# The front of an embedding and state-space kernel as one unrolled block: text tables by 0/1 products, taps, tree and norm between the batches, rows kept in SBUF

## The diff under test

- The front is one block without loops: the eight batches are written out, and taps, text tree and norm are placed between their halves.
- The 120 gathers of table rows and the tables in DRAM are gone. The ids of all 616 tokens are gathered (10 indirect transfers), turned, stored, broadcast to all partitions as bf16 (15 x 640 each), compared with the partition's number, and the resulting 0/1 rows are multiplied with the tables, each split into three bf16 parts.
- The means of the tree's norms are taken out of the weights beforehand (centred W_bin), the powers of GpSimd are replaced by VectorE's inverse root.
- h (now hh) and ut are allocated outside both functions; the rows are normalised from SBUF as the batches come (`normed`), the reload of hh is gone, the copies to h1 are stored batch by batch. The second load hl stays, behind the stores.
- The preparation of later weights moves behind the convolution's loop.

```diff
-def stage_front(nc, t, w, h1d, krev_d):
+def stage_front(nc, t, w, hh, ut, h_out, kr_stored, h1d, krev_d):
 # SyncE
-                with sp.Fori(0, B // 2) as it:
-                    for k in range(2):
-                        for u in range(2):
-                            sp.wait_ge(y_done[k], it * 2 + 1)
-                            sp.dma_start(x[u * C:(u + 1) * C, k], xv[it * 2 + k, u]).then_inc(s_x[k], 16)
+                load_x(0)
...
+                load_x(1)
+                sp.wait_ge(idt_ok, 2)
+                sp.dma_start(id_d, idt[:]).then_inc(s_idt, 16)
+                sp.wait_ge(s_idt, 16)
+                sp.dma_start(bc, rows(id_d.rearrange("j k -> (j k)"), P)).then_inc(s_bc, 16)
+                sp.wait_ge(w_zero, 3)
+                sp.wait_ge(y_done, 2)
+                load_x(2)
+                head_weights()
+                sp.wait_ge(y_done, 4)
+                load_x(3)
+                layer_weights()
+                store_h(0)
...
+                sp.wait_ge(y_done, 12)
+                load_x(7)
+                sp.wait_ge(op_done, 2)
                 for dst, n in ((cosb, "c_cos"), (sinb, "c_sin")):
...
                 sp.wait_ge(kr_ok, 1)
                 sp.dma_start(krev_d, kr[:]).then_inc(kr_stored, 16)
 # TensorE
+                half(2, 0)
+                turn(1)
+                half(2, 1)
+                pe.wait_ge(tab_ok, 2)
+                pe.wait_ge(oh_ok, 3)
+                for bank in (2, 3, 4):
...
+                                    pe.matmul(ex[D * c:D * c + D, bank, 0:n], tabs[:, k, v, e, :], pick(oh, 2 * c + e, 4), start=(e == 0 and v == 0 and k == 0), stop=False, skip_group_check=True)
...
+                half(3, 0)
+                turn(2)
+                half(3, 1)
+                pe.wait_ge(inv_ok, 1)
                 for c in range(NC2):
...
+                half(4, 0)
+                turn(3)
+                half(4, 1)
 # then products of the operators, level 2, half(5), level 2 turned, half(6), level 3, half(7)
+                pe.wait_ge(ev_ok, 1)
+                pe.wait_ge(s_tab, 64)
+                taps_pair(0)
+                turn(7)
+                taps_pair(1)
 # GpSimd
-                for b in range(B):
-                    for j in range(4):
-                        pool.indirect_dma_start(gl[:, b, j, :], None, tl_d, ...).then_inc(s_gath, 16)
-                        pool.indirect_dma_start(gr[:, b, j, :], None, tr_d, ...).then_inc(s_gath, 16)
-                    for j in range(NOP):
-                        pool.indirect_dma_start(go[:, b, j, :], None, to_d, ...).then_inc(s_gath, 16)
+                for a in range(TT):
+                    pool.indirect_dma_start(idn[:, a, 0:NLEAF], None, t["L0_txt_leaf_ids"], ...).then_inc(s_rows, 16)
+                    pool.indirect_dma_start(idn[:, a, NLEAF:NL], None, t["L0_txt_op_ids"], ...).then_inc(s_rows, 16)
 # VectorE
+                def normed(a0, a1, b0, b1):
+                    n, m = (a1 - a0) * (b1 - b0), b1 - b0
+                    src, dst = h[:, a0:a1, b0:b1, :], ut[:, :, 2 + a0:2 + a1, b0:b1].rearrange("p d a b -> p a b d")
...
+                    one(red(row(0).rearrange("p (a b) -> p a b", b=m), src, AX.X, ALU.add))
+                    one(ts(row(1), row(0), -1.0 / D, None, ALU.mult))
+                    one(op(cut(hc), src, bcast(row(1)...), ALU.add))
+                    one(op(hq[:, 0:n], hc[:, 0:n], hc[:, 0:n], ALU.mult))
+                    one(red(row(0), hq[:, 0:n], AX.X, ALU.add))
+                    one(ts(row(2), row(0), 1.0 / D, EPS, ALU.mult, ALU.add))
+                    inverse_root(nc, ch, row(3), row(2), row(1))
+                    one(op(dst, cut(hc), bcast(row(3)...), ALU.mult))
+                ts(oh0, leaves, vid[:, 0:1], None, ALU.is_equal).then_inc(oh_ok, 1)
+                ts(oh1, leaves, vid[:, 1:2], None, ALU.is_equal).then_inc(oh_ok, 1)
+                ts(oho, oho, vid[0:NOPS, 0:1], None, ALU.is_equal).then_inc(oh_ok, 1)
 # the convolution's function
-def stage_ssm(nc, t, w, h1d, krev_d, h2d):
+def stage_ssm(nc, t, w, hh, ut, h1_out, h1d, krev_d, h2d):
-                    sp.dma_start(hh[:].rearrange("p (a b) d -> p b a d", b=B)[:, b], h1d[b].rearrange("(a p) d -> p a d", p=P)).then_inc(s_h, 16)
-                act.wait_ge(s_h, 16 * B)
+                act.wait_ge(h1_out, 16 * (B + 1))
                 for b in range(B):
                     act.dma_start(grp(hl, b), view(h1d, b)).then_inc(s_hl, 16)
-                v.wait_ge(s_h, 16 * B)
-                ch.step(red(stat[:, 0], hh[:], AX.X, ALU.add))
...
-                ch.step(tt(ut[:, :, 2:2 + NA, :]..., hh[:]..., bcast(stat[:, 3]..., D), ALU.mult))
                 v.wait_ge(s_hl, 16 * B)
                 v.wait_ge(mh_ok, 2)
                 with v.Fori(0, D // (2 * HC)) as it:
```

## The program it belongs to

```python
# B=8, C=64, T=128, V=64, D=64, NP=16 patches; L = V*NP + 77 = 1101 rows a batch
xf  = rfft(patches(x, 16, stride 8, edge pad), norm='ortho')       # 9 frequencies x 64 channels
img = concat(xf.real, xf.imag) @ W.T                               # (8, 1024, 64)

h = LN(comp_emb[leaf_ids]) * gamma + beta                          # 8 leaves of each of 2048 structures
while h.shape[1] > 1:                                              # 3 levels of a binary tree
    cat = concat(op_emb[op_ids[level]], h[:, 0::2], h[:, 1::2])
    h = LN(cat @ W_bin + b_bin) * gamma + beta
txt = where(x_txt > 1, h[:, 0][x_txt], 0)                          # (8, 77, 64)

h = concat(img, txt)
K = ifft(dplr_spectrum(Lambda, P, Q, B, C, step)).real             # taps of a 1101-long causal convolution
u = layernorm(h)
h = h + LN(gelu(gelu(conv(u, K) + D*u) @ W_fc.T + b_fc) + u) * ln_g + ln_b
out = h + ffn(layernorm(h))                                        # 4 heads, 4 experts: not touched
```

## Baseline

| | before |
|---|---|
| time, median of 3 | 1988.82 us (1974.7 to 1992.1) |
| profiled execution, time / span | 1981.13 us / 1979.3 us |
| PE busy, share of the span | 1451.5 us, 73% |
| DVE / ACT / POOL busy | 890.1 / 726.0 / 549.6 us |
| bytes moved by DMA | 142.69 MB |
| granted clock of TensorE, mean | 0.79 |

### One profiled run, no edit

How to read it: one execution, slowest core, us unless ns; L and a number is a source line. 1 busy time by engine, 2 the same in 40 slices (tenths; PEclk the granted TensorE clock), 3 DMA queues, 4 the chain that set the end, 5 groups by cost and what they waited for, 6 DMA issues and landing times.

```text
span 1979.3 us, 33568 instructions
## 1 busy us (share of the span) xinstructions
PE 1451.5 (73%) x11700; PEld 717.9 (36%) x11700; DVE 890.1 (45%) x1710; ACT 726.0 (37%) x841; POOL 549.6 (28%) x755
## 2 busy tenths in 40 slices
PE   6730455207998239988988988978988988998963
PEld 5300232107995104433333433433333433433321
DVE  1000144554226573544654554464564463473343
ACT  0000000000122005656456456456456455456640
POOL 3677200101103403223223213223223223213331
PEclk9855677558995558989879789789889888788985
DMA  6502571086840245043044034025026035017000
GB/s 111 100 16 37 95 174 15 0 228 213 299 167 12 66 81 74 10 96 58 10 90 70 10 86 73 10 66 94 10 63 97 3 70 96 1 47 115 1 13 7
DMA packets 147148, 142.69 MB, mean 72 GB/s; under 512 B 85097, under 2 KB 112273, under 8 KB 146975
## 3 DMA queue, kind: packets, MB, share of 16 engines
q1 hardware_dynamic: 127934, 133.51, 31.4%
q10 hardware_dynamic: 14720, 4.87, 1.2%
q0 software_dynamic: 4352, 2.43, 0.8%
HBM read 110.57 MB, written 25.44 MB: 69 GB/s over the span
## 4 chain that ended last, share of the span: by engine, by line
PE 36%; DVE 12%; issue 5%; DMA 4%; POOL 4%; ACT 2%; SPq 2%; DVEq 0%; POOLq 0%; ACTq 0%
PE b_pso L1737 11%; PE b_pss L1713 10%; POOL b_stat L1848 3%; PE b_psm L1764 3%; DMA qk_parts_b<-b_qs 2%; PE b_psm L1781 2%; ACT b_pb L1829 2%; PE b_psm L1793 2%; DMA b_qop<-bound_part 2%; PE b_psm L1776 2%; PE b_psm L1696 1%; PE b_psm L1773 1%; DVE b_rq L1971 1%; PE b_psm L1798 1%; SPq L1651 1%
## 5 line engine op out<-in xcount | busy, mean ns | idle before, releaser
L1829 ACT ACTIVATE b_pb<-b_pss 128x1024 f32<-128x1024 f32 (+2 forms) x736 | 667.6, 937 | 575.3 <-PE b_pss L1713 440.8
L1867 POOL TENSOR_SCALAR_AFFINE_SELECT b_pb<-b_pb 128x256 f32<-128x256 f32 (+1 forms) x544 | 231.9, 444 | 837.1 <-ACT b_pb L1829 832.8
L1737 PE MATMUL b_pso<-b_pb,b_vop 128*32 128x77 f32 (+4 forms) x5376 | 406.6, 417 | 29.0 <-POOL b_pb L1867 27.4
L1713 PE MATMUL b_pss<-b_qop,b_kop 97*128 97x512 bf16 (+3 forms) x1536 | 374.3, 362 | 52.2 <-issue 43.9
L1713 PEld LDWEIGHTS b_pss<-b_qop,b_kop 97*128 97x128 bf16 x1536 | 126.6, 107 | 284.4 <-ACT b_pb L1829 133.1
L1737 PEld LDWEIGHTS b_pso<-b_pb,b_vop 128*32 128x32 f32 x5376 | 121.8, 120 | 229.7 <-issue 141.5
L714 PE MATMUL psc<-tz,ub 128*32 128x128 f32 x2304 | 127.7, 277 | 37.7 <-DVE ub L828 37.7
L714 PEld LDWEIGHTS psc<-tz,ub 128*32 128x32 f32 x2304 | 127.0, 110 | 38.3 <-issue 37.8
L2052 DVE TENSOR_TENSOR b_ofm<-b_pso,b_mk 128x512 f32<-128x512 f32 (+1 forms) x96 | 51.8, 539 | 191.1 <-PE b_pso L1737 188.3
L1848 POOL TENSOR_TENSOR b_stat<-b_stat,b_mh 128x18 f32<-128x18 f32 x34 | 108.9, 3220 | 38.8 <-DVE b_stat L2123 27.3
L1764 PEld LDWEIGHTS b_psm<-w_mixer,b_ofm 128*128 128x128 f32 (+1 forms) x576 | 81.0, 215 | 94.3 <-issue 74.1
(11 more groups left out here) (326 smaller groups left out, 1578.3 us busy)
## 6 DMA issues: line engine op xcount, KB each, us to landing
tz<-taps SPq DMA_DIRECT2D x64, 576.0 KB, 4.5
b_qop<-qk_parts_b SPq DMA_DIRECT2D x192, 144.0 KB
stream<-in_x SPq DMA_DIRECT2D x16, 1024.0 KB
qk_parts_b<-b_qs SPq DMA_DIRECT2D x16, 864.0 KB, 5.3
b_kop<-qk_parts_b SPq DMA_DIRECT2D x192, 36.0 KB
b_mk<-b_mskf SPq DMA_DIRECT2D x128, 36.0 KB, 3.8
qk_parts_b<-b_ks SPq DMA_DIRECT2D x8, 432.0 KB, 3.9
h<-h ACTq DMA_DIRECT2D x9, 256.0 KB, 4.1
```

The source lines that it names most:

```text
L1713: mm = pe.matmul(pss[:, u % 2, b, col:col + w], lhs, qop[:, n, e, q0:q0 + w], start=True, stop=True, skip_group_check=True)
L1737: mm = pe.matmul(pso[VW * ee:VW * (ee + 1), (3 * n + x) % 2, q0 - QT * x:q0 - QT * x + w], vop[0:r, j, n, :], pb[0:r, slot_, b, cc:cc + w] ...
L1829: nc.scalar.activation(pb[:, s % PB, 0:nb, 0:w], pss[:, s % 2, 0:nb, 0:w], ACT.Exp, scale=float(HD) ** 0.5).then_inc(exped, 1)
L1867: ins = pool.affine_select(out=v_, in_=v_, compare_op=ALU.is_ge, fill=0.0, base=0, pattern=pat, channel_multiplier=-1)
```

## Timing with the edit

Change in run time: -12.4%.

The kernel after takes 1743.91 us (median of 4, 1732.8 to 1746.65) beside 1990.46 us for the kernel before on the same runs: ratio 0.8757, 95% interval 0.8686 to 0.8827, so 246.6 us less. The profiled executions took 1732.8 and 1981.13 us. The forecast was 1765 us with a range of 1730 to 1805.

The account below looks back on a forecast made before the run. Neither TensorE nor DMA was taken to bound the stretch before the convolution, where matmuls crawled beside GpSimd's gathers. Convolution start moves from 456.39 to near 230 us: 1988.8 - 226 is about 1765 us, range 1730 to 1805.

Parts of the forecast that it names:

- The gaps between the embedding's matmuls belong to the gathers and go with them: Embedding, 59 to 247 us: matmuls stand 1.79 to 2.5 us apart; ten id gathers replace 136, so this crawl should go.
- the two fast batches at 59 us: Embedding before the change: two batches took 16.44 us at 59 us, set against the slow matmuls with the gathers running.
- The case for slower: the gaps belong to instruction delivery under any heavy transfer: Ahead of the convolution: two stretches of 136 us each would give about 2037 us; slower by over 1% had chance 0.03.
- Text, taps and norm lie between the batches: Front: taps, tree and norm go between embedding batches; 5 us norm passes and the 7.89 us ut write leave the end.
- g is ready near 40 us as now: Start of the front, ahead of the embedding: g ready near 40 us, unchanged from the kernel before.
- The taps are stored near 205 us: End of the front: kr stored near 205 us, with VectorE's work some 125 us, TensorE's some 140, and waits between.
- The convolution still waits for hl, the second load of h, some 25 us behind the front: Between front and convolution: hl is still loaded, 19.5 us of issue, so the convolution starts near 230 us.
- The rest stays: Everything from the convolution's start on: no change in time; the whole saving, 226 us, lies ahead of it.

## Looking back

### Why the prediction held, and where it was off

The main cause of the gain is the removal of the gathers on GpSimd. With these 120 gathers alone taken out of the kernel before (their tiles filled with a constant), it took 1866.6 instead of 1989.6 us: 123 us, half of the 246.6 us. The other half is the new arithmetic, the norm from SBUF and what VectorE now does beside the embedding (about 80 us together) and the placing of text and taps between the batches on TensorE (40 to 45 us). These shares come from the starts of the convolution in one chain: 456.4 us before, 334.4 without the gathers, 254.0 in the new kernel with text and taps behind the embedding, 208.7 in the new kernel. They are from one trace each.

- *The gaps between the embedding's matmuls belong to the gathers and go with them.* Right. Without gathers the loop runs without these gaps and ends at 151 us instead of 274. The forecast counted the taps from 247 us on, where the last turn of the embedding still runs. It also set the two fast batches at 59 us against a time "with the gathers running"; the gathers had begun at 58.3 us, and the hold-up set in later. The written-out loop with the gathers kept took 1984.2 us and has the same one matmul in 2.8 us, and the new kernel with 104 gathers put back took 1827.1 us, started the convolution 98.7 us later and crawls again in its table products. Writing the code out is no cure for this; it is what lets other work be placed between the batches.
- *The case for slower: the gaps belong to instruction delivery under any heavy transfer.* It did not come. In the new kernel the DMA engines are busy 0.96 of the stretch from 31 to 160 us, where the old embedding had 0.35 from 59 to 247 us, and TensorE is busy 111.6 of 129 us.
- *Text, taps and norm lie between the batches.* Right: with text and taps back behind the embedding on TensorE and ScalarE, and the same arithmetic, the new kernel took 1784.0 us, 40 us more. The norm stayed beside the batches in that run, so its own share isn't known.
- *g is ready near 40 us as now.* This step failed. It was ready at 30.7 us: the DFT products now stand in four row bands of the array and run side by side, 8.3 us busy for 128 of them instead of 27.6, at the same time for one (364 and 366 ns), as the grouping by line shows, of the kernel after first (busy us, mean ns of one, idle before):

```profile
L389 PE MATMUL ex<-dft,n_early 18*128 18x16 f32 x128 | 8.3, 364 | 17.0 <-issue 17.0
```

  and the same grouping of the kernel before:

```profile
L346 PE MATMUL psw<-dft,stream 18*128 18x16 f32 x128 | 27.6, 366 | 12.9 <-DMA fold<-in_c_fold 10.5 <-issue 2.4
```

  The Trainium skill, page TensorEngine Tiling (Array Packing), section Overview, gives up to four times for at most 32 rows; the trace agrees as far as 3.3 times. Whether the earlier g shortened the front isn't shown: with text and taps behind the embedding, the embedding ended at 151 us as in the old kernel without gathers, whose g came 12 us later.
- *The taps are stored near 205 us.* Mis-sized: the store is issued at 176.2 and the front ends at 179.9 us, 25 us early. Besides the 9 us of g, the forecast took TensorE's work ahead of the convolution for 140 us and VectorE's for 125; the stretches add up to 127.0 and 115.6 us. Two halves of the taps now run side by side as well, and their products take 11.7 us (6.7 and 5.0 us in the timeline) where those of the kernel before took 25.7 us, at another granted clock. How the 25 us divide among these isn't shown.
- *The convolution still waits for hl, the second load of h, some 25 us behind the front.* Right in kind, near in size: it starts 28.8 us behind it. 19.6 us of that are the issue of the eight loads by ScalarE; VectorE is released by the last of them at 208.2 us.
- *The rest stays.* Right: 1522 us from the convolution on in the traces of both kernels.

In sum the step that was off is the length of the front, forecast at 205 and measured at 180 us; the wait for hl, forecast at 25, took 4 us more. That makes the time 21 us lower than the 1765 forecast (whose sum, 1988.8 - 226, is 1763 before rounding).

### What to carry to other kernels

Look for gathers issued by GpSimd one by one beside work of TensorE: their price is not their own time but that of everything that waits for TensorE's next instruction or signal, and it shows as "issue" gaps of equal length and as late releases. Where the rows to be looked up come from a small table, 0/1 products on TensorE avoid it (here 15 lookups of 616 tokens took some 10 us of TensorE, after three comparisons of 1.4 to 1.6 us on VectorE, ten gathers of ids and a broadcast of 2.4 MB). And read the gain of a large rewrite stage by stage: here half of it could be had by one part.

### What the runs showed that I had not expected

- A stream of gathers on GpSimd, one in 1.16 to 1.27 us, slowed TensorE to one matmul in 2.8 us, whatever the matmul: fp32 in a loop, fp32 written out, or bf16 of another shape. The number of rows in a gather did not matter (77 or 8), nor did the bytes moved by the DMA engines. The number of packets for a gather was 32 each time, so it wasn't tried.
- The stream does no harm at first. In the kernel before, the gathers begin at 58.3 us, the matmuls from 59.2 to 75.6 us run at full pace and their signals arrive on time; the first late signal comes at 101.4 us, and the gaps between matmuls begin at 90 us.
- The hold-up reaches back: signals of TensorE came late before its own instructions did, and they too come at the pace of one matmul in 2.8 us. VectorE in the kernel before, from the first late signal on:

```profile
101.36 0.69 DVE L524 COPY h<-pst 128x512 f32 x1 [24.89 <-remote]
146.16 0.69 DVE L524 COPY h<-pst 128x512 f32 x1 [44.11 <-issue]
168.55 0.63 DVE L517 COPY y<-psy 64x448 f32<-64x448 f32 x1 [21.69 <-remote]
190.86 0.69 DVE L519 COPY y<-psy 64x512 f32<-64x512 f32 x1 [21.69 <-remote]
...
213.37 0.63 DVE L517 COPY y<-psy 64x448 f32<-64x448 f32 x1 [21.69 <-remote]
```

  The first two copies wait for two folds that had both ended by 79.1 us. They start 44.8 us apart, 16 times 2.8 us, and a fold is 16 matmuls in the trace; the next three follow 22.3 to 22.5 us apart, 8 times 2.8 us, and a group of the embedding is 8. So it looks as if the other engines see TensorE's work completed at one matmul in 2.8 us, far behind the times at which the trace has its matmuls, and as if the gaps were the backlog of that; no run tests this reading. The view names no instruction of TensorE for these releases; that the copies wait for its folds and groups is read from the kernel. In the new kernel with 104 gathers put back, a fold's signal came 42 us late.
- It also outlasts the gathers: the last of those of 8 rows was issued at 151.7 us, and single matmuls with gaps of 2.21 us stand in the trace up to 172 us.

What in a gather instruction does this stays open. A queue that holds TensorE's signals or records and empties slowly while gathers are issued would fit these points, but no run here shows it, and all runs here were recorded, so whether an execution without recording is held up as much wasn't tried. The Trainium skill, page NOTIFIC — the notification-queue block, section Interfaces, says that this block can hold back the engines whose records it takes when an internal queue has filled up; no run here shows whether it did.
